# TensorE projects v ahead of q and k for two positions, GpSimd chooses earlier, a SiLU table load moves, and three small products are added

## The chip, the cores and the metric

One Trainium2 chip, all 8 cores, one program on each. The time is that of one execution in device microseconds on the slowest core; the number given is the median over the runs.

## The reference

The input x has 4 positions of 512 rows of 512 numbers. Two layers are added to it. The first takes the layer-normalised x and the context to a simulated FP8 (scaled by the largest magnitude of the whole tensor) and multiplies them; the second is a small attention over the 4 positions with routed heads.

```python
x = x + fp8(layernorm(x)) @ fp8(ctx) + bias
h = silu(previous position * conv_w[:, 0] + layernorm(x) * conv_w[:, 1])
q, k, v, g = silu(h @ Wq), h @ Wk, h @ Wv, h @ Wg
# q and k are turned by rotary angles
scores = softmax(einsum(v, router_w))          # 2 routes per head
masked = scores * onehot(argmax(scores))       # the route chosen
norm = 1 / how often this route was chosen up to here
qk = tril(q_exp @ k_exp.T / 4)                 # pairs with the same route
o = head_normalise(qk @ v)
out = x + (silu(g) * o) @ Wout
```

The fourth position needs the choices and keys of all four, so its work comes last.

## The kernel before

Each core owns 64 rows of each of the 4 positions, held as two tiles of 128 rows (positions 0 and 1, positions 2 and 3), and reads all of x and the context for the two global maxima. Every engine runs one stream of instructions in the order of the code; semaphores tie them together.

Ahead of 37 us, x and the context arrive and their maxima are taken. Then comes the first layer. VectorE makes the context's scale (`s_sc`). ScalarE's `take_own` (L255) copies the core's turned rows out of PSUM, and `ctx_z_round` (L258) scales a position of the context, rounds it to FP8 and saturates it. VectorE makes two further parts, `ctx_a` and `ctx_c`. TensorE's `attend` (L813) needs `ctx_z` of both positions of its tile. Beside this TensorE multiplies Wv with a centring matrix (L829), and ScalarE copies the result (`take_wv`, L263). TensorE's order is written by hand with small products of no use to the result (`keep_warm`, L779, and `keep_on`, L785) between the stages.

VectorE adds the product to x (`add_x1`, L483) and normalises it, GpSimd giving the power of -0.5 (L743). TensorE turns the normalised rows (`turn_x1`, L838). `silu_first` (L271) makes y of position 0 out of them with SiLU, and TensorE's `project` (L849) multiplies y with Wqk, Wv and Wg, 16 recorded products to a group: `project_qk`, `project_v`, `project_g`, each for a position l. ScalarE copies each out (`take_qk` L290, `take_v` L295 to L300, `take_g` L304).

GpSimd's `choices` (L714 to L721) needs v of its position; counts follow, and from them VectorE's `share_of` makes weights. `claims` (L738) needs those. VectorE's `turn`, `dot`, `pick` and `weigh` (L568 to L580) then make o of a position, and `gate` (L591) multiplies it with silu(g). ScalarE squares o (L308), VectorE's `head_squares` sums it, and GpSimd's `head_powers` (L752, L753) raises it to -0.5: once for positions 0 and 1 together and once for 2. For position 3 ScalarE takes the root (L312), for which a Sqrt table is loaded (L355). `norm` (L601) gives z. TensorE turns z (`turn_z`, L892), ScalarE copies it (L316), `project_rows` (L903) multiplies positions 0 and 1 with Wo, and `project_halves` (L916) positions 2 and 3. VectorE adds the rows and SP stores.

Activation functions come in tables. The program names no loads but two tiny activations that are there to bring a table in (`silu_warm` at L328 and `root_warm` at L355); the build puts a load ahead of each activation whose function isn't in the table that was loaded last.

Of the kernel before, what the change touches and what calls it, by code (L numbers as in the profile page):

```python
# [10 lines left out]
def xattn_ffn_kernel(nc: bass.Bass, x, ctx, mask, w_qk, w_v_turned, w_g, w_o, w_taps, w_routes, c_ident, c_centre,  # L11
# [5 lines left out]
    ACT = mybir.ActivationFunctionType  # L17
    AX = mybir.AxisListType.X

    P, TILES, D = x.shape  # L20
# [23 lines left out]
    with ExitStack() as es:  # L44
# [15 lines left out]
        ident16 = sb("ident16", [P, P], bf16)  # L60
# [7 lines left out]
        half, mhalf = sb("half", [P, 1]), sb("mhalf", [P, 2 * HEADS])  # L68
# [133 lines left out]
        def _(act):  # L202
# [50 lines left out]
            def take_own(t):  # L253
                act.wait_ge(s_xqT, t + 1)
                nc.scalar.activation(xqT[:, 0, t, :], ps_xq[t][:, 0:K * P // 2].bitcast(bf16), ACT.Copy).then_inc(s_xqe, 1)  # L255
# [31 lines left out]
            def take_qk(l):  # L287
                act.wait_ge(s_QK, l + 1)
                to = raw if l < L - 1 else turned
                nc.scalar.activation(to[:, l, 0:P], ps_qk[l][:, 0:P], ACT.Silu)  # L290
                nc.scalar.activation(to[:, l, P:2 * P], ps_qk[l][:, P:2 * P], ACT.Copy).then_inc(s_qe, 1)

            def take_v(l):
                act.wait_ge(s_V, l + 1)
                nc.scalar.activation(route[:, l, :].rearrange("p (j h) -> p j h", j=2),  # L295
                                     ps_v[l][:, 0:2 * BLOCK].rearrange("p (j n) -> p j n", j=2)[:, :, P:BLOCK],
                                     ACT.Abs).then_inc(s_route, 1)
                nc.scalar.activation(v[:, l, :], ps_v[l][:, 0:2 * BLOCK], ACT.Copy).then_inc(s_ve, 1)
                act.wait_ge(s_route, l + 1)
                nc.scalar.activation(th[:, l, :], route[:, l, :], ACT.Tanh, scale=0.5).then_inc(s_th, 1)  # L300

            def take_g(l):
                act.wait_ge(s_G, l + 1)
                nc.scalar.activation(sg[:, l, :], ps_g[l][:, 0:HALF], ACT.Silu).then_inc(s_ge, 1)  # L304

            def square_o(first, n):
                act.wait_ge(s_o, first + n)
                nc.scalar.activation(osq[:, first:first + n, :], o[:, first:first + n, :], ACT.Square).then_inc(s_osq, n)  # L308
# [5 lines left out]
            def take_zT(l):  # L314
                act.wait_ge(s_zT, l + 1)
                nc.scalar.activation(zT[:, l, :], ps_zT[l][:, 0:HALF], ACT.Copy).then_inc(s_zTe, 1)  # L316

            take_own(0)
            act.wait_ge(s_sc, 1)
            ctx_z_round(0)  # L320
# [4 lines left out]
            ctx_z_round(3)  # L325
            take_own(1)
            take_wv(4)
            nc.scalar.activation(silu_warm[:, :], mhalf[:, 0:1], ACT.Silu)  # L328
            silu_first()
            tap_here(0)  # L330
            take_wv(5)
# [9 lines left out]
            silu_y(2, 2, 4)  # L341
            silu_y(3)
            take_g(0)
            take_qk(2)
            take_v(2)
            square_o(0, 2)
            take_qk(3)
            take_g(1)
            take_v(3)
            square_o(2, 1)  # L350
            take_g(2)
            take_zT(0)
# [9 lines left out]
        def _(dve):  # L362
# [147 lines left out]
            def turn(l):  # L510
                dve.wait_ge(s_turns, 16)
                dve.wait_ge(s_qe, l + 1)
                groups = raw[:, l, :].rearrange("p (g x j) -> p g x j", x=2, j=HDK // 2)
                cos = turns[:, l, 0, :].unsqueeze(1).broadcast_to([P, 16, HDK])
                sin = turns[:, l, 1, :].rearrange("p (x j) -> p x j", x=2).unsqueeze(1).broadcast_to([P, 16, 2, HDK // 2])
                nc.vector.tensor_tensor(tmp[:, 0, :].rearrange("p (g j) -> p g j", j=HDK),
                                        raw[:, l, :].rearrange("p (g j) -> p g j", j=HDK), cos, ALU.mult)
                link(nc.vector.tensor_tensor(tmp[:, 1, :].rearrange("p (g x j) -> p g x j", x=2, j=HDK // 2),
                                             groups[:, :, ::-1, :], sin, ALU.mult))
                link(nc.vector.tensor_tensor(turned[:, l, :], tmp[:, 0, :], tmp[:, 1, :], ALU.add))  # L520

            def dot(first, n):

                if first + n == L:
                    dve.wait_ge(s_qe, L)
                at = 0
                for l in range(first, first + n):
                    ins = nc.vector.tensor_tensor(dprod[:, at:at + (l + 1) * P].rearrange("p (m n) -> p m n", m=l + 1),
                                                  turned[:, l, 0:P].unsqueeze(1).broadcast_to([P, l + 1, P]),
                                                  turned[:, 0:l + 1, P:2 * P], ALU.mult)  # L530
                    at += (l + 1) * P
                link(ins)
                to = dots[:, DOT_AT[first] * HEADS:DOT_AT[first] * HEADS + at // HDK]
                link(nc.vector.tensor_reduce(to, dprod[:, 0:at].rearrange("p (g j) -> p g j", j=HDK), AX, ALU.add))
# [23 lines left out]
            def weigh(l):  # L558
                n = l + 1
                dve.wait_ge(s_pick, l + 1)  # L560
                if l < 2:
                    dve.wait_ge(s_weight, 1)
                    link(nc.vector.tensor_tensor(coef[:, l, 0:n, :], coef[:, l, 0:n, :],
                                                 weight[:, l, :].unsqueeze(1).broadcast_to([P, n, HEADS]), ALU.mult))
                values = spent[:, 2048:2048 + n * 2 * BLOCK].rearrange("p (g c) -> p g c", c=BLOCK)[:, :, 0:P]
                by = coef[:, l, 0:n, :].rearrange("p m (j h) -> p (m j) h", j=2).unsqueeze(3).broadcast_to([P, 2 * n, 4, HDV])
                to = o[:, 0, :] if l == 0 else wprod[:, WAT[l]:WAT[l] + n * HALF]
                ins = nc.vector.tensor_tensor(to.rearrange("p (g h d) -> p g h d", h=4, d=HDV),  # L568
                                              values.rearrange("p g (h d) -> p g h d", h=4), by, ALU.mult)
                if l == 0:  # L570
                    ins.then_inc(s_o, 1)
                    return
                link(ins)
                part = [wprod[:, WAT[l] + m * HALF:WAT[l] + (m + 1) * HALF] for m in range(n)]
                if l == 2:
                    link(nc.vector.tensor_tensor(part[0], part[0], part[2], ALU.add))
                if l == 3:
                    both = wprod[:, WAT[l]:WAT[l] + 2 * HALF]
                    link(nc.vector.tensor_tensor(both, both, wprod[:, WAT[l] + 2 * HALF:WAT[l] + 4 * HALF], ALU.add))
                nc.vector.tensor_tensor(o[:, l, :], part[0], part[1], ALU.add).then_inc(s_o, 1)  # L580

            def head_squares(first, n):
                dve.wait_ge(s_osq, first + n)
                nc.vector.tensor_reduce(hvar[:, first:first + n, :].rearrange("p l h -> p (l h)"),  # L584
                                        osq[:, first:first + n, :].rearrange("p l (h d) -> p (l h) d", d=HDV),
                                        AX, ALU.add).then_inc(s_hvar, 1)

            def gate(first, n):
                dve.wait_ge(s_ge, first + n)
                dve.wait_ge(s_o, first + n)  # L590
                nc.vector.tensor_tensor(og[:, first:first + n, :], o[:, first:first + n, :], sg[:, first:first + n, :],  # L591
                                        ALU.mult).then_inc(s_og, n)
# [47 lines left out]
            pick(1)  # L640
            weigh(0)
            weigh(1)
            turn(2)
            dot(2, 1)
            share_of(2, 1)
            head_squares(0, 2)
            pick(2)
            weigh(2)
            dot(3, 1)
            gate(0, 2)  # L650
            norm(0, 2)
            share_of(3, 1)
            head_squares(2, 1)
            gate(2, 1)
            pick(3)
            weigh(3)
# [10 lines left out]
        def _(pool):  # L667
# [85 lines left out]
                nc.gpsimd.tensor_tensor(hrstd[:, those, :], hvar[:, those, :],  # L753
                                        mhalf[:, 0:n * HEADS].rearrange("p (l h) -> p l h", l=n), ALU.pow).then_inc(s_hrstd, 1)

            head_powers(0, 2)
            choices(3, 1)
            count_fourth()
            claims(3)
            head_powers(2, 1)  # L760

        @block.tensor
        def _(pe):
# [17 lines left out]
            def keep_on(n):  # L781

                pe.wait_ge(s_x1, 1)
                for _ in range(n):
                    nc.tensor.matmul(ps_qk[0][:, 0:P], ident16[:, :], ident16[:, :], start=True, stop=True)  # L785

            def turn_own(t):
                pe.wait_ge(s_xq, t + 1)
# [144 lines left out]
            project_v(1)  # L933
            turn_x1(1)
            project_g(0)
            project_qk(2)
            project_v(2)
            project_qk(3)
            project_g(1)
            project_v(3)  # L940
            project_g(2)
            project_g(3, (0, 1, 2))
            turn_z(0)
# [1 line left out]
            project_g(3, (3,))  # L945
            project_rows()
            turn_z(2)
            turn_z(3)
            project_halves(2)
            project_halves(3)  # L950
# [62 lines left out]
```

## Time and profile before

| | |
|---|---|
| median of 3 runs | 91.23 us (91.22 to 91.25) |
| profiled execution | 90.98 us |
| its span on the slowest core (core 2) | 88.9 us |
| spans of the cores 0 to 7 | 87.5, 87.2, 88.9, 88.6, 87.9, 87.9, 88.0, 87.8 us |
| mean granted clock, cores 0 to 7 | 0.999, 1.000, 0.977, 0.998, 1.000, 0.998, 1.000, 1.000 |
| busy: TensorE, VectorE, ScalarE, GpSimd | 56.1, 66.6, 45.2, 28.4 us |
| chain that ended last, by engine | PE 25%, DVE 20%, DMA 15%, ACT 15%, POOL 13% |

The profile is that of the slowest core. A row of a timeline gives the start and the duration of an instruction, or of several that were merged (xN), and in brackets how long the engine was idle ahead of it and whose work ended that. A product's recorded duration has a tail of some 0.2 us that overlaps the next. The granted clock is a share of 2.4 GHz; its lower level, 1.2 GHz, is 0.50.

### The profile page before, as it was taken

To read this page: it belongs to the slowest core of one execution; us is meant where nothing else is said; L and a number is where in the kernel's file an instruction comes from. 1 tells how busy PE (TensorE), PEld (TensorE's weight loads), DVE (VectorE), ACT (ScalarE), POOL (GpSimd) and SP (SyncE) were. 2 spreads that over 40 slices of the span, in tenths; PEclk is the share of its full clock that TensorE was granted. 3 is DMA by queue.
4 is the path that set the end of the run, shared out by engine and by line. 5 is a ranking of instruction groups with operands and counts; after the bars stand their busy time and mean duration, and the time that the engine had idled before them with its cause. 6 is when DMAs were issued, how large, how long until landed. Compare 5 with 4: busy or idle time off the path is not lost.

```text
span 88.9 us, 1363 instructions; the slowest of 8 cores (87.2 to 88.9 us)
## 1 busy us (share of the span) xinstructions
PE 56.1 (63%) x465; PEld 38.8 (44%) x465; DVE 66.6 (75%) x139; ACT 45.2 (51%) x110; POOL 28.4 (32%) x46
## 2 busy tenths in 40 slices
PE   0690000000000999694996899999999999947970
PEld 0210000000000999592485776766788764304530
DVE  1071983899999999699987997879898995974110
ACT  0609099676950066299999950229243326541000
POOL 0002944869200248700001000014134996930000
PEclk9999999999999999999999999999999999998598
DMA  2999999989999999899500000040000000001111
GB/s 33 326 162 294 307 313 332 227 230 402 424 332 241 312 355 286 283 383 354 236 26 0 0 7 0 20 98 0 0 7 0 0 0 0 0 0 62 64 59 59
DMA packets 3640, 13.85 MB, mean 156 GB/s; under 512 B 817, under 2 KB 1457, under 8 KB 2481
## 3 DMA queue, kind: packets, MB, share of 16 engines
q1 hardware_dynamic: 3344, 13.69, 48.0%
q10 hardware_dynamic: 290, 0.08, 0.5%
q8 instruction: 4, 0.07, 0.3%
q14 instruction: 2, 0.02, 0.0%
HBM read 12.98 MB, written 0.52 MB: 152 GB/s over the span
## 4 chain that ended last, share of the span: by engine, by line
PE 25%; DVE 20%; DMA 15%; ACT 15%; POOL 13%; issue 4%; POOLq 3%; SPq 1%; DVEq 0%
DMA X<-in_x 15%; PE bank L849 14%; ACT ctx_z L258 9%; DVE xmax L381 8%; PE bank L916 6%; POOL hrstd L753 4%; DVE cmax L387 4%; POOLq L44 3%; PE bank L813 3%; DVE hvar L584 2%; ACT Wv L263 2%; DVE bst L394 1%; POOL xq L694 1%; POOL val L693 1%; SPq L170 1%
## 5 line engine op out<-in xcount | busy, mean ns | idle before, releaser
L773 PE MATMUL bank<-ident,rmax 128*128 128x128 f32 x2 | 0.8, 486 | 22.1 <-DVE rmax L431 22.1
L235 ACT ACTIVATE squares<-X,nmean 128x512 f32<-128x512 f32 x16 | 11.1, 714 | 6.1 <-DVE nmean L399 6.0
L773 PEld LDWEIGHTS bank<-ident,rmax 128*128 128x128 f32 x2 | 0.5, 310 | 23.8 <-issue 23.8
L381 DVE TENSOR_REDUCE xmax<-squares 128x2 f32<-128x1024 f32 x8 | 9.5, 1207 | 0.3 <-ACT squares L235 0.3
L387 DVE TENSOR_REDUCE cmax<-craw 128x1 f32<-128x1024 f32 x8 | 9.3, 1208 | 0.0
L394 DVE BATCH_NORM_STATS2 bst<-X 128x6 f32<-128x512 f32 x6 | 3.9, 686 | 6.5 <-DMA X<-in_x 6.5
L849 PE MATMUL bank<-Wqk,y 128*64 128x256 f32 x64 | 7.7, 381 | 0.6 <-ACT y L271 0.6
L849 PE MATMUL bank<-Wv,y 128*64 128x264 f32 x64 | 7.9, 386 | 0.0
L779 PE MATMUL bank<-ident 128*128 128x128 bf16 x98 | 7.8, 257 | 0.0
L258 ACT ACTIVATE ctx_z<-craw,sc 128x2048 fp8e4<-128x2048 f32 x4 | 7.8, 1998 | 0.0
L849 PE MATMUL bank<-Wg,y 128*64 128x256 f32 x64 | 7.7, 382 | 0.0
L779 PEld LDWEIGHTS bank<-ident 128*128 128x128 bf16 x98 | 7.7, 120 | 0.1
L743 POOL TENSOR_TENSOR ln<-ln,mhalf 128x1 f32<-128x1 f32 x2 | 1.1, 548 | 19.8 <-DVE ln L488 19.8
L753 POOL TENSOR_TENSOR hrstd<-hvar,mhalf 128x16 f32<-128x16 f32 (+1 forms) x2 | 6.3, 3126 | 0.2
L849 PEld LDWEIGHTS bank<-Wqk,y 128*64 128x64 f32 x64 | 5.3, 137 | 2.2 <-issue 1.0
L685 POOL TENSOR_TENSOR tree<-X 128x512 f32<-128x512 f32 x4 | 5.1, 1270 | 3.7 <-DMA X<-in_x 3.7
L849 PEld LDWEIGHTS bank<-Wv,y 128*64 128x64 f32 x64 | 5.5, 137 | 1.5
L849 PEld LDWEIGHTS bank<-Wg,y 128*64 128x64 f32 x64 | 5.1, 137 | 1.7 <-issue 0.3
L767 PE MATMUL bank<-mask_row,ones 1*64 1x512 f32 x8 | 3.7, 1066 | 3.0 <-DMA mask_row<-in_mask 3.0
L916 PE MATMUL bank<-Wo,X 128*64 128x256 f32 x32 | 5.4, 510 | 0.0
L462 DVE TENSOR_SCALAR ctx_a<-craw,sc 128x2048 fp8e4<-128x2048 f32 x4 | 5.1, 1281 | 0.1
L678 POOL TENSOR_TENSOR xm<-xm,X 128x512 f32<-128x512 f32 x2 | 2.5, 1259 | 8.0 <-ACT xm L241 8.0
(129 smaller groups left out, 122.8 us busy)
## 6 DMA issues: line engine op xcount, KB each, us to landing
X<-in_x SPq DMA_DIRECT2D x3, 1024.0 KB, 13.7
craw<-in_ctx SPq DMA_DIRECT2D x4, 512.0 KB, 22.0
craw<-in_ctx SPq DMA_DIRECT2D x2, 1024.0 KB, 21.6
X<-in_x SPq DMA_DIRECT2D x2, 512.0 KB, 5.7
Wvt<-in_w_v_turned SPq DMA_DIRECT2D x1, 1024.0 KB, 26.3
Wqk<-in_w_qk SPq DMA_DIRECT2D x1, 1024.0 KB, 23.7
Wg<-in_w_g SPq DMA_DIRECT2D x1, 1024.0 KB, 24.9
Wo<-in_w_o SPq DMA_DIRECT2D x1, 1024.0 KB, 26.6
```

The source lines that it names most:

```text
L235: ins = nc.scalar.activation(squares[:, n % 3, i % PARTS, :], X[:, i, :], ACT.Square, bias=nmean[:, i:i + 1], accum_out=None if c in MOMEN ...
L258: nc.scalar.activation(ctx_z[:, l, :], craw[:, l, :], ACT.Identity, scale=sc[:, 0:1], saturate=True).then_inc(s_ctx_z, 1)
L381: nc.vector.tensor_reduce(xmax[:, c * PARTS:(c + 1) * PARTS], squares[:, n % 3, :, :], AX, ALU.max).then_inc(s_xmax, 1)
L387: return nc.vector.tensor_reduce(cmax[:, h:h + 1], craw[:, h // 2, h % 2 * width:(h % 2 + 1) * width], AX, ALU.max, apply_absolute_value=True)
L394: ins = nc.vector.bn_stats(bst[:, i, :], X[:, c * PARTS + i, :])
L462: nc.vector.tensor_scalar(ctx_a[:, l, :], craw[:, l, :], sc[:, 0:1], 0.5, ALU.mult, ALU.mult, saturate=False).then_inc(s_ctx_a, 1)
L685: link(nc.gpsimd.tensor_tensor(here[:, :, :], X[:, at, 0:D // 2], X[:, at, D // 2:], ALU.add))
L753: nc.gpsimd.tensor_tensor(hrstd[:, those, :], hvar[:, those, :], mhalf[:, 0:n * HEADS].rearrange("p (l h) -> p l h", l=n), ALU.pow).then_i ...
L767: ins = nc.tensor.matmul(ps_mask[l // 2][rows(l % 2), :], ones[:, 0:TOK], mask_row[:, l, :], start=True, stop=True)
L779: nc.tensor.matmul(ps_spare[:, 0:P], ident16[:, :], ident16[:, :], start=True, stop=True)
L849: ins = nc.tensor.matmul(ps[rows(h), 0:width], y[:, l // 2, k, rows(l % 2)], w[:, k, h * width:(h + 1) * width], start=k == 0, stop=k == K ...
L916: ins = nc.tensor.matmul(ps_out[l][rows(c), 0:HALF], zT[:, l, j * P + h * TOK:j * P + (h + 1) * TOK], Wo[:, b, c * HALF:(c + 1) * HALF], s ...
```

## The change

Four orders change and one function is added. ScalarE's `silu_warm` moves from behind `take_wv(4)` to ahead of `take_own(0)`. TensorE projects v of position 2 ahead of its q and k, and v of position 3 ahead of its q and k and of g of position 1; ScalarE's copies follow. VectorE gates positions 0 and 1 one by one, takes the shares and the first head squares ahead of the dots of 2, and those of 3 ahead of the dots of 3. GpSimd's `head_powers(0, 2)` moves behind `choices(3, 1)` and `count_fourth()`. `keep_on_late(3)` puts three products of identity with identity between the last two `turn_z`.

```diff
--- before.py
+++ after.py
@@ -315,6 +315,7 @@
                 act.wait_ge(s_zT, l + 1)
                 nc.scalar.activation(zT[:, l, :], ps_zT[l][:, 0:HALF], ACT.Copy).then_inc(s_zTe, 1)
 
+            nc.scalar.activation(silu_warm[:, :], mhalf[:, 0:1], ACT.Silu)
             take_own(0)
             act.wait_ge(s_sc, 1)
             ctx_z_round(0)
@@ -325,7 +326,6 @@
             ctx_z_round(3)
             take_own(1)
             take_wv(4)
-            nc.scalar.activation(silu_warm[:, :], mhalf[:, 0:1], ACT.Silu)
             silu_first()
             tap_here(0)
             take_wv(5)
@@ -341,12 +341,12 @@
             silu_y(2, 2, 4)
             silu_y(3)
             take_g(0)
+            take_v(2)
             take_qk(2)
-            take_v(2)
             square_o(0, 2)
+            take_v(3)
             take_qk(3)
             take_g(1)
-            take_v(3)
             square_o(2, 1)
             take_g(2)
             take_zT(0)
@@ -640,17 +640,18 @@
             pick(1)
             weigh(0)
             weigh(1)
+            gate(0, 1)
             turn(2)
-            dot(2, 1)
             share_of(2, 1)
             head_squares(0, 2)
+            dot(2, 1)
             pick(2)
             weigh(2)
+            share_of(3, 1)
             dot(3, 1)
-            gate(0, 2)
+            head_squares(2, 1)
+            gate(1, 1)
             norm(0, 2)
-            share_of(3, 1)
-            head_squares(2, 1)
             gate(2, 1)
             pick(3)
             weigh(3)
@@ -753,9 +754,9 @@
                 nc.gpsimd.tensor_tensor(hrstd[:, those, :], hvar[:, those, :],
                                         mhalf[:, 0:n * HEADS].rearrange("p (l h) -> p l h", l=n), ALU.pow).then_inc(s_hrstd, 1)
 
-            head_powers(0, 2)
             choices(3, 1)
             count_fourth()
+            head_powers(0, 2)
             claims(3)
             head_powers(2, 1)
 
@@ -783,6 +784,12 @@
                 pe.wait_ge(s_x1, 1)
                 for _ in range(n):
                     nc.tensor.matmul(ps_qk[0][:, 0:P], ident16[:, :], ident16[:, :], start=True, stop=True)
+
+            def keep_on_late(n):
+
+                pe.wait_ge(s_zTe, 1)
+                for _ in range(n):
+                    nc.tensor.matmul(ps_zT[0][:, 0:P], ident16[:, :], ident16[:, :], start=True, stop=True)
 
             def turn_own(t):
                 pe.wait_ge(s_xq, t + 1)
@@ -933,11 +940,11 @@
             project_v(1)
             turn_x1(1)
             project_g(0)
+            project_v(2)
             project_qk(2)
-            project_v(2)
+            project_v(3)
             project_qk(3)
             project_g(1)
-            project_v(3)
             project_g(2)
             project_g(3, (0, 1, 2))
             turn_z(0)
@@ -945,6 +952,7 @@
             project_g(3, (3,))
             project_rows()
             turn_z(2)
+            keep_on_late(3)
             turn_z(3)
             project_halves(2)
             project_halves(3)
```

ScalarE, from the last scaling of its own rows (mag) to the first y; `xqT` are the turned rows, `ctx_z` the scaled context, `Wv` the centred weights:

```order
 L250 ACTIVATE mag<-X,nb,rs 128x512
+L318 ACT_TABLE_LOAD
+L318 ACTIVATE silu_warm<-mhalf 128x1
 L255 ACTIVATE xqT<-bank 128x512
+L258 ACT_TABLE_LOAD
 L258 ACTIVATE ctx_z<-craw,sc 128x2048 x3
 L263 ACTIVATE Wv<-bank 128x264 x4
```

```order
 L263 ACTIVATE Wv<-bank 128x264
-L328 ACT_TABLE_LOAD
-L328 ACTIVATE silu_warm<-mhalf 128x1
+L271 ACT_TABLE_LOAD
 L271 ACTIVATE y<-bank,taps 128x64 x4
 L279 ACTIVATE conv<-bank,taps 128x64 x4
```

One load stood ahead of y; now there are three, the first with the tiny activation, one ahead of `ctx_z` and one ahead of y. The last stands behind the wait for the turned rows (`s_xnT`).

GpSimd, behind the claims of position 2, before:

```order
L738 TENSOR_TENSOR claim<-same,weight 128x24
L752 TENSOR_SCALAR hvar<-hvar 128x16
L753 TENSOR_TENSOR hrstd<-hvar,mhalf 128x16
L714 TENSOR_SCALAR wins<-craw 128x8
L718 TENSOR_TENSOR agree<-wins 128x32
L721 TENSOR_SCALAR same<-agree 128x32
```

and with the change:

```order
L739 TENSOR_TENSOR claim<-same,weight 128x24
L715 TENSOR_SCALAR wins<-craw 128x8
L719 TENSOR_TENSOR agree<-wins 128x32
L722 TENSOR_SCALAR same<-agree 128x32
L733 TENSOR_TENSOR pairs<-same 128x16
L734 TENSOR_TENSOR cnt<-pairs 128x8
L753 TENSOR_SCALAR hvar<-hvar 128x16
L754 TENSOR_TENSOR hrstd<-hvar,mhalf 128x16
```

The power of positions 0 and 1 (hrstd, 128x16) moved behind the five instructions of the choice and the count of position 3.

VectorE, from the weighing of position 2 to that of 3 (`share` and `weight` of position 3, its dots, the gates L591 and the norm L601 of 0 and 1):

```order
 L580 TENSOR_TENSOR X<-craw 128x256
+L539 RECIPROCAL share<-cnt 128x8
+L541 SCALAR_TENSOR_TENSOR weight<-th,share 128x8
 L528 TENSOR_TENSOR craw<-craw 128x512
 L534 TENSOR_REDUCE dots<-craw 128x32
-L591 TENSOR_TENSOR X<-X,craw 128x512
+L584 TENSOR_REDUCE hvar<-X 128x8
+L591 TENSOR_TENSOR X<-X,craw 128x256
 L601 TENSOR_TENSOR X<-X,hrstd 128x512
-L539 RECIPROCAL share<-cnt 128x8
-L541 SCALAR_TENSOR_TENSOR weight<-th,share 128x8
-L584 TENSOR_REDUCE hvar<-X 128x8
```

The share and the weight moved ahead of the dots, the head squares of 2 ahead of the norm, and the gate before the norm is half as wide.

## Rows read from the trace of the kernel before

**Rows 1.** The cores: span and mean granted TensorE clock.

```profile
core 2: 88.9 us, clock 0.977
core 3: 88.6 us, clock 0.998
```

**Rows 2.** ScalarE's timeline, 37 to 60: start, us, engine, line, operation, [idle before].

```profile
37.30 0.60 ACT L255 ACTIVATE xqT<-bank 128x512 bf16<-128x512 bf16 x1 [2.47 <-PE bank L792]
37.79 5.78 ACT L258 ACTIVATE ctx_z<-craw,sc 128x2048 fp8e4<-128x2048 f32 x3
...
47.36 1.28 ACT L328 ACT_TABLE_LOAD   x1
48.66 0.20 ACT L328 ACTIVATE silu_warm<-mhalf 128x1 f32<-128x1 f32 x1
48.76 0.91 ACT L271 ACTIVATE y<-bank,taps 128x64 f32<-128x64 f32 x4
...
59.44 1.14 ACT L279 ACTIVATE conv<-bank,taps 128x128 f32<-128x128 f32 x4 [1.70 <-PE bank L838]
```

**Rows 3.** TensorE's timeline, 38 to 59, same columns.

```profile
38.44 2.02 PE L829 MATMUL bank<-centre,Wvt 128*128 128x132 f32 x16
41.73 1.05 PE L813 MATMUL bank<-ctx_z,xqT 128*64 128x512 fp8e4 x8 [1.27 <-ACT ctx_z L258]
...
47.71 0.66 PE L838 MATMUL bank<-ident,xn 128*128 128x128 f32 x4 [0.42 <-DVE xn L492]
...
49.21 1.95 PE L849 MATMUL bank<-Wqk,y 128*64 128x256 f32 x16 [0.56 <-ACT y L271]
...
58.96 0.66 PE L838 MATMUL bank<-ident,xn 128*128 128x128 f32 x4
```

**Rows 4.** GpSimd's timeline, 68 to 79.

```profile
68.95 3.51 POOL L753 TENSOR_TENSOR hrstd<-hvar,mhalf 128x16 f32<-128x16 f32 x1
72.55 0.26 POOL L714 TENSOR_SCALAR wins<-craw 128x8 f32<-128x8 f32 x1
...
74.27 0.20 POOL L733 TENSOR_TENSOR cnt<-pairs 128x8 f32<-128x8 f32 x1
...
75.72 2.74 POOL L753 TENSOR_TENSOR hrstd<-hvar,mhalf 128x8 f32<-128x8 f32 x1
```

**Rows 5.** VectorE's timeline, 72 to 81.

```profile
72.79 0.69 DVE L601 TENSOR_TENSOR X<-X,hrstd 128x512 f32<-128x512 f32 x1
...
75.70 1.22 DVE L568 TENSOR_TENSOR craw<-craw,coef 128x1024 f32<-128x1024 f32 x1
...
78.56 0.42 DVE L601 TENSOR_TENSOR X<-X,hrstd 128x256 f32<-128x256 f32 x1 [0.45 <-POOL hrstd L753]
...
79.99 0.42 DVE L601 TENSOR_TENSOR X<-X,hrstd 128x256 f32<-128x256 f32 x1
```

**Rows 6.** TensorE's timeline, 74 to 87.

```profile
74.77 3.65 PE L903 MATMUL bank<-Wo,X 128*64 128x512 f32 x16
79.04 0.44 PE L892 MATMUL bank<-ident,X 128*128 128x128 f32 x2 [0.62 <-DVE X L601]
80.47 0.44 PE L892 MATMUL bank<-ident,X 128*128 128x128 f32 x2 [0.99 <-DVE X L601]
80.84 5.36 PE L916 MATMUL bank<-Wo,X 128*64 128x256 f32 x32
```

**Rows 7.** ScalarE's timeline, 75 to 80.

```profile
75.22 1.28 ACT L355 ACT_TABLE_LOAD   x1
...
78.15 0.42 ACT L308 ACTIVATE X<-X 128x256 f32<-128x256 f32 x1 [1.43 <-DVE X L580]
...
79.56 0.36 ACT L316 ACTIVATE X<-bank 128x256 f32<-128x256 f32 x1
```

**Rows 8.** One stretch: us, busy TensorE, weights, VectorE, ScalarE, GpSimd, granted clock, DMA.

```profile
82.00:83.00 1.00, 1.00 (x8) 0.55 (x6) 0.00 (x0) 0.00 (x0) 0.00 (x0) 0.50 0.65 227
```

**Rows 9.** TensorE's last group on core 3.

```profile
82.25 3.67 PE L916 MATMUL bank<-Wo,X 128*64 128x256 f32 x32
```

## The prediction

> **What bounds the kernel now.** I read the cores first: core 2 is the slowest of the profiled execution, with a mean granted clock of 0.977, core 3 is 0.3 us behind it at 0.998 [rows 1]. The profiled time is 90.98 us for a span of 88.9, so 2.08 us lie around the span; core 3 alone would have given 88.6 + 2.08 = 90.7. The median of the runs, 91.23, is 0.25 above the profiled time. I sum against core 3 and add 0.25 at the end. All other times below are core 2's.
>
> Then the chain of waits and ScalarE's timeline. From 37.3 to 48.8 ScalarE is on the chain: it copies the turned rows, makes ctx_z three times, and later loads the SiLU table and makes y [rows 2]. In rows 2 the reader should see three things: 2.47 us of idleness ahead of the copy at 37.30; ctx_z following it without a pause, so the scale was there by then; and a table load of 1.28 us at 47.36 with y right behind it. TensorE waits at both places: 1.27 us until ctx_z allows the attention at 41.73, and 0.56 until y(0) allows the projections at 49.21 [rows 3]. From there TensorE works without a pause down to 73 us, so what makes y(0) late makes everything late.
>
> Near the end the chain goes through GpSimd's long power of heads 0 and 1 (3.51 us), its choice for position 3 behind it, and the short power of 2.74 [rows 4]; then through VectorE and the last transposes to the halves at 80.84 [rows 5, 6].
>
> **The table load.** The diff moves one line. The order of the built program shows more: one load becomes three in this stretch. The first, with its tiny SiLU, falls into the 2.47 us ahead of the copy at 37.30 [rows 2]: 1.28 + 0.20 = 1.48, hidden with 1.0 to spare. The second stands ahead of the first ctx_z, because that instruction (scaled Identity with saturation) isn't in the table just loaded. The third stands ahead of y(0), where SiLU is needed again, and behind the wait for the transposed rows.
>
> Second load: the copy ends at 37.90, the load runs 37.92 to 39.20, ctx_z starts at 39.22 in place of 37.79 [rows 2]: **1.43**. The start at 37.79 used 0.11 of overlap that a load doesn't allow. Nothing covers it, because TensorE already waited for ctx_z. The attention moves from 41.73 to 43.16, and the transposes of normalised rows, which end the chain behind it, from 47.71 to 49.14 [rows 3].
>
> Third load: it waits for the first transposed rows. How long these take is seen at position pair 1: transposes at 58.96 [rows 3], ScalarE's first use at 59.44 [rows 2], 0.48. So the load starts at 49.62, not at 47.36 + 1.43 = 48.79, where ScalarE would be free. It ends at 50.90, y(0) starts at 50.92 in place of 48.76: **+2.16**. (The tiny SiLU, 0.20, is gone from here.) TensorE's projections start at 51.37. Lower bound, if the load did not wait: 48.79 + 1.30 = 50.09, +1.33. Upper bound: 1.28 twice and the wait, +2.3.
>
> **What gains at the end.** I keep the old clock and add 2.16 afterwards. v(2) is projected one group of 16 products earlier, v(3) two; a group takes some 1.75 (1.95 with 0.2 of tail [rows 3]), and the total stays. No DMA is added or moved. I lay the new order of VectorE and GpSimd out with the durations of the trace. g(0) starts 0.6 behind the transposes of 58.96 [rows 3]; with v(2), qk(2) and v(3) behind it that makes 4 x 1.75, to 66.6, and v(3) is copied by 67.4 (0.8 for the wait and two copies, an estimate from 0.48 and 0.36 [rows 2, 3, 7]). The choice, which took from 72.55 to 74.47 behind the power [rows 4], now runs 67.7 to 69.6. The price: the long power, 0.4 behind that, starts at 70.0 in place of 68.95 and ends at 73.50, in place of 72.46. The norm of heads 0 and 1 starts at 73.7 in place of 72.79 [rows 5], **0.9 late**. The claim for 3 follows the power at once. VectorE has its own additions: the gate of 0 and 1 is now two rows of 0.42 in place of one of 0.69 [rows 5], and o(2) comes some 0.5 later, as turning waits for qk(2) and the weights stand ahead of the dots. Both lie under the wait for the power; without it they would cost 0.15 and 0.5. Behind the norm stand one gate and one pick, some 0.46 together (an estimate from 0.42 for 256 elements [rows 5], as small ones overlap): weighing of 3 starts at 73.7 + 0.69 + 0.46 = 74.85 in place of 75.70 [rows 5], **0.85 early**. The short power ends at 77.05 in place of 78.46, which the norm of 2 waited for [rows 4, 5].
>
> o(3) is there at 77.27. ScalarE is not: its Sqrt table, loaded at 75.22, follows the copies of z(0), z(1) and g(3), which are 0.92 late, so it is free at 77.55; the square starts there in place of 78.15 [rows 7]. With VectorE's short rows behind, z(3) is done at 79.54 in place of 80.41 [rows 5].
>
> TensorE becomes the bound, by its own order. The rows' product with Wo started 1.29 behind the norm's end (73.48, then 74.77) [rows 5, 6]; now 74.40 + 1.29 = 75.69, 0.92 late. Its 3.65 contain 0.2 of tail, so z(2) turns at 79.15, though ready at 77.6. Its copy started 0.52 behind the transpose (79.04, 79.56) and took 0.36 [rows 6, 7]; with 0.06 to the wait, the halves start at 79.15 + 0.94 = 80.09 in place of 80.84: **-0.75**. z(3)'s copy comes before the second half. The three small products sit while TensorE awaits z(3): three of such bf16 products come to under 0.3 and z(3) lies 0.4 off; cost nothing. Without that cover they would cost their 0.3. I bound the gain by 0 (late power costs as much as it wins) and by 0.87, z(3)'s own.
>
> Sum with an unchanged clock: 90.7 + 2.16 - 0.75 = 92.1, and 0.25: **92.35**.
>
> **The clock.** At the end core 2's granted clock fell to its lower level, 1.2 GHz: 0.50 of full at 82 to 83 [rows 8]. Its halves took 5.36, against 3.67 on core 3 at full clock [rows 6, 9]: 1.69. What stood ahead were two waits of 0.62 and 0.99 and hardly any work from 78.2 to 80.84 [rows 6]; the other seven cores have mean clocks of 0.998 to 1.000 (table above). The change closes this hole but opens a wider one: TensorE's centring products end at 40.46 and the attention starts at 43.16, 2.70 with nothing in between, where 1.27 brought no fall on any core [rows 3]. I expect the clock to fall there on some core, and one core is enough for the time. The attention, 2.8 us of the chain, would then run at half speed for a part. Bounds: 0 and 1.69; I take **1.5**, near the measured fall, less what it spends while TensorE still waits.
>
> **Forecast:** 92.35 + 1.5 = 93.85, given as 93.9. Chance 0.45.
>
> **Rivals.**
> - *The clock holds in front.* For it: 0.56 to 1.27 of waiting did no harm. Against it: the hole doubles. 92.35; 0.18.
> - *It falls twice.* A second thin stretch lies between the attention's end and the projections: 0.42 of waiting ahead of the transposes [rows 3] stays, and the 0.56 behind them grows by 0.73 (2.16 - 1.43) to 1.3. Another 1.69: 93.85 + 1.69 = 95.5; 0.21.
> - *The end gives nothing back.* The late long power and TensorE's late rows eat the 0.75: 93.85 + 0.75 = 94.6; 0.08.
> - *The other side, faster: one load suffices.* If the SiLU table held what ctx_z uses, only the first load would run, hidden; y(0) would wait for the transposes alone, 47.71 + 0.48 = 48.19 and 0.05 in place of 48.76, 0.5 earlier. Then 90.7 - 0.5 - 0.75 + 0.25 = 89.7. It decides from the place of the second load: without it the sum is a gain. Against it stands the order, with loads at both places. 0.04. The Trainium skill (ScalarE: Activation LUTs, Table sets: the hidden batching unit) says that cheap functions such as identity are in every set, and by that rule this rival holds; the order of the built program disagrees for this form.
> - *A load costs more when it's exposed.* Behind the load at 47.36 the next ACTIVATE began 1.30 later [rows 2], so no emptying of the engine shows. If it did, one more exposed load would add its share; only 0.02. The same page (What ACT_TABLE_LOAD costs) of the Trainium skill gives 1283 ns and a drain of 1380 ns for each switch; by it the sum would be 1.38 more, 95.2. The 1.28 agrees with the row, the drain is not there.
>
> **How the numbers follow.** Time is 93.9. The range 92.1 to 95.6 reaches from the case in which the clock holds (92.35, less 0.25 for the bounds) to two falls. A measurement of this kernel can tell about 0.2% (0.18 us) from no change. Faster by over that: 0.04 (the fourth rival). Within: 0.02, for something unseen that none of the cases names, since even the best bounds together (a third load that doesn't wait, full gain at the end, a holding clock) leave 1.33 - 0.87 = 0.46 slower. Slower: 0.94.
>
> **What would show it.** Three table loads between 34 and 52 us, of 1.28 each; ctx_z 1.4 later; a wait of some 2.7 on TensorE ahead of the attention; y(0) about 2.2 later, more where the clock fell; a row of granted clock at 0.5 near 43 to 47, and perhaps near 54 to 57. At the end: the choice for 3 ahead of the 3.51 us power, no wait ahead of z(2)'s transpose, halves at full clock. The forecast is wrong if there is one load only, if the clock stays at 1.0 in front on all cores, or if the gap from TensorE's first projections to the halves (31.6 now) doesn't shrink by about 0.75.

## The result

The changed kernel takes 93.97 us in the median (93.84 to 94.23), the kernel before 91.22 (91.07 to 91.25) in the same comparison: a ratio of 1.031, with a 95% interval of 1.029 to 1.033. It is slower by 2.75 us. The profiled execution took 93.84 us with a span of 91.7 on core 1.

Five of the cores (span and mean granted clock), where [rows 1] had 88.9 and 88.6 as the longest:

```profile
core 1: 91.7 us, clock 0.963
core 2: 91.0 us, clock 0.981
core 3: 91.3 us, clock 0.963
...
core 5: 89.1 us, clock 1.000
...
core 7: 88.9 us, clock 1.000
```

The reader should see three levels of the mean clock. Call it a fall when the granted clock drops to 0.50 while TensorE still has work. Cores 5 and 7, which had none ahead of the stores, need 88.9 to 89.1 us; a mean of 0.981 is one fall, 0.963 two. Core 1, the slowest, fell twice.

ScalarE's timeline of core 2 (start, us, engine, line, operation, idle before), against [rows 2]:

```profile
35.71 1.28 ACT L318 ACT_TABLE_LOAD   x1
37.01 0.20 ACT L318 ACTIVATE silu_warm<-mhalf 128x1 f32<-128x1 f32 x1
38.17 0.60 ACT L255 ACTIVATE xqT<-bank 128x512 bf16<-128x512 bf16 x1 [0.96 <-PE bank L799]
38.79 1.28 ACT L258 ACT_TABLE_LOAD   x1
40.08 5.79 ACT L258 ACTIVATE ctx_z<-craw,sc 128x2048 fp8e4<-128x2048 f32 x3
...
51.94 1.28 ACT L271 ACT_TABLE_LOAD   x1 [2.23 <-PE bank L845]
53.23 0.93 ACT L271 ACTIVATE y<-bank,taps 128x64 f32<-128x64 f32 x4
```

All three loads are there. The first is hidden ahead of the copy at 38.17. The second fills 38.79 to 40.07, so ctx_z starts 1.91 behind the copy's start, where it was 0.49. The third was held 2.23 us by the wait for the turned rows; core 2's clock had fallen ahead of that, and on core 7, where it had not, the load was held 0.89.

TensorE's timeline of core 7, a core without a fall, against [rows 3, 6]:

```profile
38.70 2.02 PE L836 MATMUL bank<-centre,Wvt 128*128 128x132 f32 x16
43.41 1.05 PE L820 MATMUL bank<-ctx_z,xqT 128*64 128x512 fp8e4 x8 [2.70 <-ACT ctx_z L258]
...
49.39 0.66 PE L845 MATMUL bank<-ident,xn 128*128 128x128 f32 x4 [0.68 <-DVE xn L492]
...
51.66 1.95 PE L856 MATMUL bank<-Wqk,y 128*64 128x256 f32 x16 [1.34 <-ACT y L271]
...
76.84 0.65 PE L899 MATMUL bank<-ident,X 128*128 128x128 f32 x4 [1.04 <-DVE X L601]
...
78.07 3.65 PE L910 MATMUL bank<-Wo,X 128*64 128x512 f32 x16
81.66 0.44 PE L899 MATMUL bank<-ident,X 128*128 128x128 f32 x2
81.93 0.33 PE L792 MATMUL bank<-ident 128*128 128x128 bf16 x3
82.10 0.39 PE L899 MATMUL bank<-ident,X 128*128 128x128 f32 x2
82.57 3.67 PE L923 MATMUL bank<-Wo,X 128*64 128x256 f32 x32
```

From the centring products (38.70) to the first projections (51.66) it takes 12.96 us, where it took 10.77 (38.44 to 49.21): 2.19 more. From there to the halves (82.57) it takes 30.91, where it took 31.63: 0.72 less. The wait ahead of the attention grew from 1.27 to 2.70, the one behind the transposes from 0.56 to 1.34, and the two ahead of the last transposes (0.62 and 0.99) are gone. Only the wait ahead of the transposes of z(0) and z(1) is longer, 1.04.

Core 1 in stretches of 2 us (busy time of TensorE, its weights, VectorE, ScalarE, GpSimd; granted clock; DMA), against [rows 8]:

```profile
42.00:44.00 2.00, 1.14 (x6) 0.54 (x8) 1.93 (x4) 2.00 (x2) 0.00 (x0) 0.71 0.71 266
44.00:46.00 2.00, 2.00 (x12) 0.86 (x10) 0.36 (x1) 2.00 (x6) 0.00 (x0) 0.50 0.26 111
46.00:48.00 2.00, 2.00 (x21) 1.14 (x18) 0.66 (x1) 2.00 (x2) 0.00 (x0) 0.94 0.01 4
...
52.00:54.00 2.00, 1.24 (x8) 0.96 (x10) 1.14 (x3) 1.99 (x10) 0.00 (x0) 0.77 0.00 0
54.00:56.00 2.00, 2.00 (x13) 1.35 (x12) 2.00 (x7) 1.20 (x5) 0.00 (x0) 0.50 0.00 0
56.00:58.00 2.00, 2.00 (x19) 1.48 (x17) 1.97 (x4) 0.45 (x2) 0.00 (x0) 0.88 0.03 8
```

Twice the clock is at 0.50, its level of 1.2 GHz, right behind a hole, that is, a stretch in which TensorE has next to nothing to do: the wait of 2.70 us, then the waits of 0.68 and 1.34 with little work between them. Core 1's distances are 14.63 and 32.59 us, 1.67 and 1.68 more than core 7's. Of the eight cores, 1, 2, 3 and 6 fell behind the first hole and 0, 1, 3 and 4 behind the second.

Late, on GpSimd and VectorE of core 2, whose projections start 4.48 later than in the kernel before, against [rows 4, 5]:

```profile
72.10 0.25 POOL L715 TENSOR_SCALAR wins<-craw 128x8 f32<-128x8 f32 x1
...
74.83 3.10 POOL L754 TENSOR_TENSOR hrstd<-hvar,mhalf 128x16 f32<-128x16 f32 x1
...
78.95 1.70 POOL L754 TENSOR_TENSOR hrstd<-hvar,mhalf 128x8 f32<-128x8 f32 x1
```

```profile
78.11 0.69 DVE L601 TENSOR_TENSOR X<-X,hrstd 128x512 f32<-128x512 f32 x1
...
79.28 1.23 DVE L568 TENSOR_TENSOR craw<-craw,coef 128x1024 f32<-128x1024 f32 x1
...
83.48 0.43 DVE L601 TENSOR_TENSOR X<-X,hrstd 128x256 f32<-128x256 f32 x1
```

Less 4.48, the long power ends at 73.45, position 3 is weighed from 74.80 and z(3) is done at 79.43. The powers themselves are shorter than in the kernel before, 3.10 in place of 3.51 and 1.70 in place of 2.74 [rows 4].

### The profile page after: what moved, and what is told of

Read it like the earlier page. It is cut to its first block, busy times and chain, and to the rows that moved or that the text cites. A ratio compares the mean times of both kernels' runs of the same rounds, so it can differ in the third digit from the quotient of the medians.

```text
span 91.7 us, 1374 instructions; the slowest of 8 cores (88.9 to 91.7 us)
## 1 busy us (share of the span) xinstructions
PE 57.3 (63%) x468; PEld 39.3 (43%) x468; DVE 67.3 (73%) x140; ACT 48.3 (53%) x112; POOL 27.8 (30%) x46
## 4 chain that ended last, share of the span: by engine, by line
PE 35%; DVE 27%; DMA 15%; ACT 11%; POOL 5%; issue 3%; SPq 1%; DVEq 0%; POOLq 0%; ACTq 0%
PE bank L856 16%; DMA X<-in_x 15%; PE bank L820 8%; DVE xmax L381 7%; ACT ctx_z L258 4%; PE bank L923 4%; PE bank L910 4%; DVE cmax L387 4%; DVE bst L394 1%; ACT L271 1%; ACT L258 1%; POOL xq L695 1%; POOL val L694 1%; DVE dots L534 1%; SPq L170 1%
## 5 line engine op out<-in xcount | busy, mean ns | idle before, releaser
L856 PE MATMUL bank<-Wqk,y 128*64 128x256 f32 x64 | 9.2, 434 | 1.3 <-ACT y L271 1.3
L856 PEld LDWEIGHTS bank<-Wqk,y 128*64 128x64 f32 x64 | 6.1, 152 | 3.3 <-issue 1.5
L483 DVE SCALAR_TENSOR_TENSOR x<-bank,sc,xm 128x512 f32<-128x512 f32 x2 | 1.5, 752 | 5.2 <-PE bank L820 5.2
L467 DVE TENSOR_SCALAR ctx_c<-ctx_a 128x2048 fp8e4<-128x2048 fp8e4 x4 | 4.9, 1227 | 0.1
L248 ACT ACTIVATE val<-X,nb,rs 128x512 f32<-128x512 f32 x2 | 1.6, 808 | 6.2 <-POOL nb L701 6.2
```

The source lines that it names most:

```text
L467: nc.vector.tensor_scalar(ctx_c[:, l, :], ctx_a[:, l, :], HW_MAX / 2, -HW_MAX / 2, ALU.min, ALU.max, saturate=False).then_inc(s_ctx_c, 1)
L856: ins = nc.tensor.matmul(ps[rows(h), 0:width], y[:, l // 2, k, rows(l % 2)], w[:, k, h * width:(h + 1) * width], start=k == 0, stop=k == K ...
```

## The experiments

The theory was that the moved line had put two more loads on the chain, one of them behind a wait, and had opened holes behind which the clock falls, while the late parts gain. In the distances below, "front" is from the first centring products to the first projections, "end" from there to the halves; both are the same within 0.03 us on all cores of a kernel whose clock stays at full, so they are free of when a core began.

| run | front | end | time | kernel before on that chip |
|---|---|---|---|---|
| before | 10.77 | 31.63 | 91.22 | |
| changed | 12.96 | 30.91 | 93.97 | 91.22 |
| load moved alone | 12.97 | 31.63 | 95.72 | 91.06 |
| second tiny SiLU | 12.20 | 30.91 | 91.49 | 91.06 |
| first hole filled | 12.97 | 30.90 | 92.47 | 91.06 |
| all holes filled | 12.97 | 30.91 | 91.26 | 91.06 |
| table load back | 10.77 | 30.90 | 89.81 | 90.80 |
| only the late products | 10.77 | 31.63 | 89.88 | 90.80 |
| power first | 10.77 | 32.94 | 93.29 | 90.80 |
| no saturation | 10.27 | 30.91 | 89.53 | 90.80 |
| weights' copy behind | 10.49 | 30.90 | 88.80 | 91.06 |
| VectorE's old order | 10.77 | 32.64 | 91.68 | 91.06 |
| no late products | 10.77 | 30.90 | 89.10 | 91.06 |

(us; the distances are those of cores whose clock stayed at full. The four runs against 90.80 are of one chip, on which cores 4 to 7 ran a stretch at 0.81 of full clock, as the last section shows; their times hold that stretch too, their distances are free of it.)

### The load alone

```diff
+            nc.scalar.activation(silu_warm[:, :], mhalf[:, 0:1], ACT.Silu)
             take_own(0)
...
             take_wv(4)
-            nc.scalar.activation(silu_warm[:, :], mhalf[:, 0:1], ACT.Silu)
             silu_first()
```

This on the kernel before.

> The kernel before with the SiLU table load alone moved ahead of the copy of the turned rows; nothing else of the change. Theory (the load that had to be repeated ahead of ctx_z, and again ahead of y(0) behind a wait, delays everything by 2.2 us, and the hole it opens costs clock besides): TensorE's first projections 12.95 us after the start of its first centring products (10.8 before), 94.5 to 95.5 us in all, granted clock at 0.5 somewhere between 42 and 57 us on the slowest core. Rival (the loads cost little, the loss of the change is in its other parts): within 0.3 us of the kernel before, 91.2.

Ratio 1.063 (1.040 to 1.086): 4.7 us slower, at 95.72 just above the 94.5 to 95.5 expected. The front is 12.97. The slowest core's mean clock:

```profile
core 7: 93.6 us, clock 0.964
```

It fell once near 45 us and once near 86, at the end, where the old order still has its hole: two falls. In two other executions the slowest core's mean clock is 0.944, which by the same steps is three falls. The rival, that the load costs little, is out.

### The third load ahead of its wait

```diff
             take_wv(4)
+            nc.scalar.activation(silu_warm[:, :], mhalf[:, 0:1], ACT.Silu)
             silu_first()
```

This on the changed kernel.

> The changed kernel with a second tiny SiLU at the old place, so that the third load stands ahead of the wait for the turned rows. Theory (0.8 us of the 2.2 are this wait): the distance from the centring products to the projections falls from 12.96 to about 12.2 us, the hole ahead of the attention stays 2.70, and the one behind the transposes shrinks from 1.34 to about 0.6, so the second fall of the clock goes: 91.5 to 93.2 us. Rival (the load ran while ScalarE waited, its place is worth nothing): same distance, 93.9 us.

TensorE on core 0, the attention and the projections:

```profile
43.42 1.05 PE L821 MATMUL bank<-ctx_z,xqT 128*64 128x512 fp8e4 x8 [2.70 <-ACT ctx_z L258]
...
50.90 1.95 PE L857 MATMUL bank<-Wqk,y 128*64 128x256 f32 x16 [0.56 <-ACT y L271]
```

The wait behind the transposes is back at 0.56 with the 2.70 in place, and the front is 12.20. So 0.76 of the 2.19 was the load standing behind its wait. Falls behind the transposes are gone; four cores still fell once, from 42 to 44 us on. The time went from 93.97 to 91.49 (ratio to before 1.010, 0.998 to 1.022), at the lower end of my range: taking the load out from behind its wait took away the second fall and made the first cheaper. On fallen cores the front is 13.1 to 13.4, 0.9 to 1.2 more and not 1.7, since the load now runs while the late transposes are awaited.

### The holes filled

```diff
                 centre_wv(u)
+            keep_warm(46)
             attend((0, 1), "zac")
```

> The changed kernel with 46 small products of no use ahead of the attention, in the hole of 2.70 us; ScalarE's loads stay. Theory (the hole lets the clock fall, once in it or twice): no core falls near 43 to 46 us; falls behind the transposes may stay; 93.0 to 94.0 us if one fall per slowest core is left, 92.3 if none. Rival (falls come with the slower start, not with the hole): clocks and time as the changed kernel, 94.0 us.

No core fell ahead of 50 us; cores 2 and 6 fell near 51, behind the transposes. 92.47 us, 90.83 to 92.90 over the runs; the 90.83 is the one in which no core fell. With one fall left I had expected 93.0 to 94.0, too much. With the two later holes filled too:

```diff
-            keep_on(6)
+            keep_on(14)
             turn_x1(0)
-            keep_on(5)
+            keep_on(27)
```

> The changed kernel with all three holes of TensorE filled: 46 small products ahead of the attention, 8 more ahead of the transposes of normalised rows, 22 more behind them. Theory: no fall of the granted clock on any core, mean clock 1.00, spans 88.5 to 89.8, 92.2 to 92.8 us; so 1.3 to 1.6 us of the change's loss of 2.75 are the clock and the rest is ScalarE's loads less the gain at the end. Rival (the clock costs nothing on the chain): 94.0 us at mean clock 1.00.

```profile
core 3: 89.0 us, clock 1.000
```

The longest span is that of core 3. TensorE on core 1, the products in the first hole, the attention and the projections:

```profile
40.43 2.73 PE L780 MATMUL bank<-ident 128*128 128x128 bf16 x46
43.30 1.05 PE L820 MATMUL bank<-ctx_z,xqT 128*64 128x512 fp8e4 x8
...
51.55 1.95 PE L856 MATMUL bank<-Wqk,y 128*64 128x256 f32 x16
```

The attention and the projections begin where they did, front 12.97, and no core's clock fell ahead of the stores: 91.26 us, ratio to before 1.006 (1.002 to 1.010). I had expected 92.2 to 92.8. The loss against the kernel before of the same chip went from 2.75 us to 0.20, so some 2.5 of it hung on the clock, where I had given it 1.3 to 1.6.

The loads' 2.19 are still in, less the end's 0.72, which makes 1.47 and not 0.20. The rest lies in the kernel before, which falls at its own end (1.69 on a core, [rows 6, 9]): in 12 of its 13 executions on this chip at least one core's mean clock is at 0.981 or below. The one execution without took 89.76 us, 1.3 less than the median, and against it the filled kernel is 1.50 slower. That is one execution, but on another chip (the one of the last three rows of the table) the only one without a fall took 89.72.

### One load suffices

```diff
-                                     saturate=True).then_inc(s_ctx_z, 1)
+                                     saturate=False).then_inc(s_ctx_z, 1)
...
-            link(nc.vector.tensor_scalar(sc[:, 2:3], gc[:, :], FP8_EPS, 1.0 / FP8_MAX, ALU.max, ALU.mult))
+            link(nc.vector.tensor_scalar(sc[:, 2:3], gc[:, :], FP8_EPS, 2.0 / FP8_MAX, ALU.max, ALU.mult))
```

> The changed kernel with ctx_z made by the plain Identity, without saturation; so that no value leaves FP8's range, the context's scale is halved, which changes the numbers and no instruction's size. The build then puts one table load into the front in place of three. Theory (the reload ahead of ctx_z and what follows from it is the loss): TensorE's holes are back at 1.27 and below, the projections start 0.3 to 0.5 us sooner than in the kernel before relative to the centring products, 89.5 to 90.3 us. Rival (a moved load costs by itself): 91.2 us or more.

ScalarE on core 0, then TensorE:

```profile
34.46 1.28 ACT L318 ACT_TABLE_LOAD   x1
...
37.41 5.78 ACT L258 ACTIVATE ctx_z<-craw,sc 128x2048 fp8e4<-128x2048 f32 x3
...
47.87 0.93 ACT L271 ACTIVATE y<-bank,taps 128x64 f32<-128x64 f32 x4 [0.91 <-PE bank L845]
```

```profile
38.06 2.02 PE L836 MATMUL bank<-centre,Wvt 128*128 128x132 f32 x16
41.34 1.05 PE L820 MATMUL bank<-ctx_z,xqT 128*64 128x512 fp8e4 x8 [1.27 <-ACT ctx_z L258]
...
48.33 1.95 PE L856 MATMUL bank<-Wqk,y 128*64 128x256 f32 x16
```

The build now loads one table in front, the holes are back to 1.27 and less, the projections start without a wait, and the front is 10.27, 0.50 below that of the kernel before. 89.53 us (88.99 to 90.28) against 90.80 (90.18 to 91.62). The scale's factor changes values and no instruction, so what made the difference is the saturating form: plain Identity runs here on the table with SiLU.

### The late parts

The table load back at its old place, all else as changed:

> The changed kernel with the SiLU table load back at its old place; the other parts of the change stay. Theory (the late parts give 0.7 us from the projections to the halves and close the hole ahead of them): distance from the first projections to the halves 30.9 us against 31.6, no fall of the clock at the end, 90.0 to 90.6 us against 91.2. Rival (the late parts give nothing, the long power that comes later takes it back): 91.0 to 91.4 us.

End 30.90, no fall ahead of the halves, 89.81 (89.63 to 90.64) against 90.80 us (90.18 to 91.62): 1.0 less in the median.

The kernel before with `keep_on_late(3)` alone between its last two `turn_z`:

> The kernel before with only the three late small products. Theory (they lie in a wait for z(3) and are too few to matter for the clock): 91.2 us, within 0.2, same distance from the projections to the halves, 31.6. Rival (they are what keeps the clock up at the end, and the closed hole is not): 0.3 to 0.8 us faster.

89.88 against 90.80, ratio 0.990 (0.987 to 0.994). My theory here fell. The end is as long as before, yet no core fell ahead of the halves. In none of the 8 executions did one of cores 0 to 3 have a mean clock below 0.996; in the kernel before on the same chip one of them was at 0.981 or below in 11 of 12. TensorE on core 0, against [rows 6]:

```profile
78.94 0.44 PE L898 MATMUL bank<-ident,X 128*128 128x128 f32 x2 [0.62 <-DVE X L601]
79.21 0.33 PE L791 MATMUL bank<-ident 128*128 128x128 bf16 x3
80.36 0.44 PE L898 MATMUL bank<-ident,X 128*128 128x128 f32 x2 [0.82 <-DVE X L601]
80.73 3.67 PE L922 MATMUL bank<-Wo,X 128*64 128x256 f32 x32
```

Three products in the second of two waits (0.99, now 0.82 behind them) were enough to keep the clock up where it fell before. In the reordered end, which has neither wait, I took them out:

```diff
             turn_z(2)
-            keep_on_late(3)
             turn_z(3)
```

This on the kernel with the load back.

> As the run with the table load back, without the three late small products. Theory (the reordered end has no wait ahead of the transposes, so the clock does not fall there with or without them): same time as that run, within 0.2 us, no fall of the clock ahead of the halves. Rival (the products keep the clock up, as they did in the kernel before): falls ahead of the halves on some cores, 0.5 to 1.7 us more.

Ratio 0.978 (0.974 to 0.982), no fall ahead of the halves: they are not needed there. The halves now wait 0.19 us for ScalarE's copy, the place in which the three products lay. The run with the load back was on another chip, so that the two take the same time is inferred from the distances, which agree, and from the last version below, which has the products and ran beside this one.

GpSimd's power first again, on the kernel with the load back:

```diff
-            choices(3, 1)
-            count_fourth()
             head_powers(0, 2)
+            choices(3, 1)
+            count_fourth()
```

> As the run with the table load back, but GpSimd does the long power ahead of the choice for position 3, as in the kernel before; TensorE's and VectorE's new orders stay. Theory (the early choice is what lets position 3's weighing start early): the distance from the projections to the halves grows by 0.4 to 1.0 us against that run, 90.7 to 91.5 us. Rival (the gain comes from TensorE's order alone, which brings v sooner): as that run, 90.3 us.

Ratio 1.024 (1.019 to 1.029), end 32.94: 2.04 more than with the load back, where I gave 0.4 to 1.0. VectorE on core 1, the last row of o(2) and the share of 3:

```profile
70.97 0.42 DVE L580 TENSOR_TENSOR X<-craw 128x256 f32<-128x256 f32 x1
73.35 0.20 DVE L539 RECIPROCAL share<-cnt 128x8 f32<-128x8 f32 x1 [1.95 <-POOL cnt L734]
```

VectorE stands 1.95 us at the count of 3, with the dots, the gate and the norm of 0 and 1 behind it. On core 0 the clock fell in the hole that this opened and stood at 0.50 from 75 to past 80 us.

VectorE's old order with GpSimd's new one (`dot(3, 1)`, `gate(0, 2)`, `norm(0, 2)`, then `share_of(3, 1)` and `head_squares(2, 1)`):

> As the run with the table load back, but VectorE keeps the order of the kernel before; GpSimd's early choice and TensorE's new order stay. Theory (both orders are needed: the early choice delays the long power, and only VectorE's new order uses the time): distance from the projections to the halves 31.2 to 31.6 us, against 30.9 with both and 31.6 before. Rival (the early choice alone brings the gain): 30.9 us.

Ratio 1.011 (1.007 to 1.015), end 32.64, above the 31.2 to 31.6 expected. VectorE's norm, then GpSimd's long power and claim of 3:

```profile
75.20 0.69 DVE L601 TENSOR_TENSOR X<-X,hrstd 128x512 f32<-128x512 f32 x1 [1.71 <-POOL hrstd L753]
```

```profile
72.14 2.93 POOL L753 TENSOR_TENSOR hrstd<-hvar,mhalf 128x16 f32<-128x16 f32 x1
76.29 0.25 POOL L738 TENSOR_TENSOR claim<-same,weight 128x32 f32<-128x32 f32 x1 [1.22 <-DVE weight L541]
```

The norm waits 1.71 for the later power, and share and claim of 3 wait behind the norm. Either of the two new orders without the other makes the end 1.0 to 1.3 us longer than the kernel before has it, the two together 0.7 shorter. TensorE's new order, v ahead of q and k, was in all of these runs and was not tried by itself; what it gives alone is not shown.

### A version that beats both

```diff
-            take_wv(4)
             nc.scalar.activation(silu_warm[:, :], mhalf[:, 0:1], ACT.Silu)
             silu_first()
+            take_wv(4)
             tap_here(0)
```

This on the kernel with the load back.

> The run with the table load back at its old place, and ScalarE's fifth copy of centred weights moved from ahead of the load to behind the first SiLU. Theory (the load stands exposed by some 0.5 us and the copy's 0.28 lies ahead of it): the projections start 10.45 to 10.5 us behind the centring products in place of 10.77, and 0.3 us less in all than that run had against the kernel before. Rival (a later wait of TensorE for the copied weights takes it back): 10.77 or a new wait behind the first group.

```profile
38.23 2.02 PE L836 MATMUL bank<-centre,Wvt 128*128 128x132 f32 x16
...
48.72 1.95 PE L856 MATMUL bank<-Wqk,y 128*64 128x256 f32 x16 [0.28 <-ACT y L271]
```

Front 10.49, as expected, end 30.90: 88.80 us, ratio to before 0.975 (0.971 to 0.978). Beside the run without late products (89.10, front 10.77) it is 0.3 less in the median; the two spreads overlap (88.45 to 89.11 and 88.71 to 89.85), and the distance, 0.28 shorter on every core, is the firmer number.

## Why the prediction was right and where it was wrong

**The loads: right.** Forecast were three loads, 1.43 at ctx_z, a third load behind its wait, 2.16 in all. Measured: 1.43 (2.70 less 1.27) and 2.19; the third load was held 0.89 on core 7, where 0.83 had been reckoned (48.79 to 49.62). That the moved line alone does it is shown by the first run (front 12.97 with nothing else changed), and that the reload is the way, by the run without saturation and the second tiny SiLU.

**The end: right in sum.** Forecast 0.75, measured 0.72, with the steps between (end of the long power 73.50 and 73.45, weighing 74.85 and 74.80, z(3) 79.54 and 79.43). Its end is so near because two sizes made up for each other: the long power began at 70.35 and not at 70.0, and took 3.10 and not 3.51. The short one was over at 76.17 and not at 77.05, which changed nothing, as the norm of 2 did not wait for it. That either order costs 1.0 us or more without the other was not in the forecast, which priced the pair.

**The falls: place right, number wrong.** The term that was mis-sized is "one fall, 1.5" in the sum. The deciding core fell twice, for 1.67 and 1.68, 3.35 in all; this was the rival "it falls twice", to which I gave 0.21. As a price of one fall the 1.5 was fair: in front it cost 1.42 to 1.70 on the four cores. In all five executions that were recorded the slowest core has the 0.963 of two falls, with spans of 91.7 to 92.3, and it is not always the same core (1, 3, 1, 5, 7). Half the cores fell behind each hole, so one that fell behind both is among the eight. The rival's own reading was short in one place: the wait ahead of the transposes did not stay at 0.42 but grew to 0.68.

**The core that decides: wrong the other way.** I summed against core 3's 88.6, whose centring products began at 39.86, the latest of the eight. In the execution after, they began between 37.83 and 39.31, and on core 1, which decided, at 38.14. Without its falls it would have been at 91.7 - 3.35 = 88.35, where the sum had 88.6 + 1.41 = 90.0. So 1.65 too much for a late start stood against 1.85 too little for the clock. What lies around the span was 2.27 in the median, where the sum had 2.08 + 0.25 = 2.33. The forecast of 93.9 so fell beside 93.97, and that closeness is luck: two misses of opposite sign, each above 1.6 us. The ranges that came out too high where holes were filled rest, I take it, on the same late start.

**The late small products: right at nothing.** In the new order they cost and bring nothing measurable. The cover was another than reckoned, ScalarE's copy and not z(3). The prediction does not price them for the old order, where they are worth 0.9 us and my expectation had them at nothing.

The drain of 1380 ns that the Trainium skill gives for each switch (ScalarE: Activation LUTs, What ACT_TABLE_LOAD costs) shows nowhere: after each load the next activation began 1.29 to 1.30 us behind the load's start, and the load at 38.79 began 0.02 behind the copy's end. The rule of the Trainium skill that identity is in every set (the same page, Table sets: the hidden batching unit) agrees with the run without saturation, and does not hold for the saturating form, which needed its own load.

## What to carry to other kernels

A line that brings an activation table in early is only early if nothing between it and its user needs another table: look at the loads in the built program, not at the line. A load that the build puts ahead of an activation can land behind that activation's wait, where it is exposed in full. Where a wait of TensorE grows, look for its clock behind it on every core, since the slowest decides. When half the cores fall behind each of two holes, price the core that falls behind both. Try small products in the hole early: they cost nothing where the engine waits anyway. And take the start of the deciding core as a range, not from one execution.

## What the runs showed of the hardware

How little decides the clock: 0.9 us of time hung on three products of 0.06 us each in a stretch of waits of 0.62 and 0.99. The other way round, a wait of 2.70 was followed by a fall on four of eight cores and not on the other four, with the same instructions on all.

GpSimd's power of one and the same shape took 3.51 us in the kernel before, 3.10 in the changed one and 2.93 with either order alone (128x16), and the shorter one 2.74, 1.70 and 2.17 to 2.72 (128x8), on every core within 0.01. So its time depends on what surrounds it; on what, is not shown.

In the four runs of one chip (load back, late products alone, power first, no saturation) cores 4 to 7 all went to 0.81 of full clock for 11 to 14 us from 64 us on, a level that is neither of the two others, while cores 0 to 3, which ran the same products, did not. In all 12 executions of the kernel before on that chip cores 4 to 7 have mean clocks of 0.957 to 0.974, so it came with the chip and not with a version. Core 4 with the load back:

```profile
64.00:76.00 12.00, 12.00 (x92) 8.59 (x90) 10.78 (x25) 3.69 (x13) 9.23 (x15) 0.81 0.00 0
```

Its end took 31.93 us against 30.90 on the other die; the distances in the table are those of cores 0 to 3. The Trainium skill (TensorE: Matmul & The Clock Gate, Seeing it yourself) tells of a third state of 13/16 for a whole die once three of its cores run dense products. Level and extent agree with these rows; dense products alone do not account for them, as the other die ran the same ones without it. Elsewhere the level showed only briefly at the end, on two cores of the run with VectorE's old order; why that chip had it so long stays open.
